# Two layers of gated cross-attention and mixture of experts: the exact maximum of each shift placed at the end of two engines' programs

### What is the reference?

```python
att = jnp.where(causal[None, None], att, -jnp.inf)
y = jnp.einsum('bhqk,bhkd->bhqd', jax.nn.softmax(att, axis=-1), v)
...
attc = jnp.einsum('bhqd,bhkd->bhqk', qc, kc) * scale
y = y + jnp.einsum('bhqk,bhkd->bhqd', jax.nn.softmax(attc, axis=-1), vc)
...
x = x + jnp.tanh(g_xattn[0]) * _L0_xattn_ref(_layernorm(x, axis=-1), ctx_512, ...)
x = x + jnp.tanh(g_ffn[0]) * _L0_ffn_ref(_layernorm(x, axis=-1), ...)
x = x + jnp.tanh(g_xattn[1]) * _L1_xattn_ref(_layernorm(x, axis=-1), ctx_512, ctx_512, ...)
x = x + jnp.tanh(g_ffn[1]) * _L1_ffn_ref(_layernorm(x, axis=-1), ...)
```

### What was edited?

On both engines the body of the exact maximum leaves the place of the choice. There a compare-and-branch goes to one of two labels: that of the body, or that of a short block with the increments, which follows at once and ends in a branch to the next block. The bodies are written after the last instruction of the usual program, each ending in a branch back; the usual program ends with a branch over all of them to the end. The work of either path is as before.

```diff
@@ VectorE @@
-            def choose_shift(F, i, groups):
+            def choose_shift(F, i):
                 spare_read(dve, (F, "count", i))
                 general = dve.value_load(flag[:], min_val=0, max_val=1)
                 calls = shift_calls(F, i)
-                done, n = slabs_before(F, i), len(jobs_before(F, i))
-                with dve.If(general == 1):
-                    wait_positive(dve, y_step, groups)
-                    m, k = done, n
-                    for a in calls:
...
-                with dve.Else():
-                    dve.sem_inc(slab_reduced, sum(SLABS[a] for a in calls))
-                    dve.sem_inc(max_ready, len(calls))
-                    dve.sem_inc(max_taken, len(calls))
+                n = len(jobs_before(F, i))
+                dve_from[F, i] = nc.cur_bb
+                dve.br_eq(general, 1, f"dve_max_{F + 1}_{i}", f"dve_bound_{F + 1}_{i}")
+                nc.switch_bb(f"dve_bound_{F + 1}_{i}", parent=dve_from[F, i])
+                dve.sem_inc(slab_reduced, sum(SLABS[a] for a in calls))
+                dve.sem_inc(max_ready, len(calls))
+                dve.sem_inc(max_taken, len(calls))
+                dve.br(f"dve_on_{F + 1}_{i}")
+                nc.switch_bb(f"dve_on_{F + 1}_{i}", parent=dve_from[F, i])
                 dve.wait_ge(max_taken, n + len(calls))
...
+            def exact_max(F, i, groups):
+
+                nc.switch_bb(f"dve_max_{F + 1}_{i}", parent=dve_from[F, i])
...
+                dve.br(f"dve_on_{F + 1}_{i}")
...
+            dve_last = nc.cur_bb
+            dve.br("dve_end")
+            for F, i, groups in branches:
+                exact_max(F, i, groups)
+            nc.switch_bb("dve_end", parent=dve_last)
@@ TensorE @@
-            def exact_max(F, i, last):
+            def max_branch(F, i):
 
                 spare_read(pe, (F, "count", i))
                 general = pe.value_load(flag[:], min_val=0, max_val=1)
                 calls = shift_calls(F, i)
+                pe_from[F, i] = nc.cur_bb
+                pe.br_eq(general, 1, f"pe_max_{F + 1}_{i}", f"pe_bound_{F + 1}_{i}")
+                nc.switch_bb(f"pe_bound_{F + 1}_{i}", parent=pe_from[F, i])
+                pe.sem_inc(slab_scored, sum(SLABS[a] for a in calls))
+                pe.sem_inc(max_turned, len(calls))
+                pe.br(f"pe_on_{F + 1}_{i}")
+                nc.switch_bb(f"pe_on_{F + 1}_{i}", parent=pe_from[F, i])
+
+            def exact_max(F, i, last):
+
+                nc.switch_bb(f"pe_max_{F + 1}_{i}", parent=pe_from[F, i])
+                calls = shift_calls(F, i)
                 done, n = slabs_before(F, i), len(jobs_before(F, i))
-                with pe.If(general == 1):
-                    wait_positive(pe, probs_ready, last)
...
-                with pe.Else():
-                    pe.sem_inc(slab_scored, sum(SLABS[a] for a in calls))
-                    pe.sem_inc(max_turned, len(calls))
+                wait_positive(pe, probs_ready, last)
...
+                pe.br(f"pe_on_{F + 1}_{i}")
...
-                    exact_max(F, i, last)
+                    max_branch(F, i)
+                    branches.append((F, i, last))
...
+            pe_last = nc.cur_bb
+            pe.br("pe_end")
+            for F, i, last in branches:
+                exact_max(F, i, last)
+            nc.switch_bb("pe_end", parent=pe_last)
```

More of the change, by code:

```diff
@@ L1008, in choose_shift @@
                     split(shift[a], shift_parts[a], shift_split[a])
+            def exact_max(F, i, groups):
+                nc.switch_bb(f"dve_max_{F + 1}_{i}", parent=dve_from[F, i])
+                calls = shift_calls(F, i)
+                done, n = slabs_before(F, i), len(jobs_before(F, i))
+                wait_positive(dve, y_step, groups)
+                m, k = done, n
+                for a in calls:
+                    per = SLABS[a] // (H * TT)
+                    for h in range(H):
+                        for t in range(TT):
+                            for part in range(per):
+                                dve.wait_ge(slab_scored, m + 1)
+                                cols = P * (t + 1) if a == SELF else (SLAB if part == 0 else S - SLAB)
+                                dve.tensor_reduce(slab_max[:, t, h, part:part + 1], slab(m)[:, 0:cols],
+                                                  AX.X, ALU.max).then_inc(slab_reduced, 1)
+                                m += 1
+                    dve.wait_ge(slab_reduced, m)
+                    dve.tensor_reduce(row_max[:], slab_max[:, :, :, 0:per], AX.X, ALU.max).then_inc(max_ready, 1)
+                    dve.wait_ge(max_turned, k + 1)
+                    dve.tensor_scalar(shift[a], slab(0)[0:H, 0:T], -1.0, None, ALU.mult)\
+                       .then_inc(max_taken, 1)
+                    k += 1
+                dve.br(f"dve_on_{F + 1}_{i}")
             def output(gg):
@@ L1199, in side @@
                 elif kind == "shift":
-                    choose_shift(F, i, groups)
+                    choose_shift(F, i)
+                    branches.append((F, i, groups))
                 elif kind == "yT":
@@ L1271, in side @@
                         dve.sem_inc(out_ready, 1)
+            dve_from = {}
+            branches = []
             groups = 0
@@ L1344, in exact_max @@
                 calls = shift_calls(F, i)
-                done, n = slabs_before(F, i), len(jobs_before(F, i))
-                with pe.If(general == 1):
-                    wait_positive(pe, probs_ready, last)
[L1348 to L1376, removed]
-                        for t in range(TT):
[L1378 to L1381, removed]
@@ new lines, in max_branch @@
+                nc.switch_bb(f"pe_on_{F + 1}_{i}", parent=pe_from[F, i])
+            def exact_max(F, i, last):
+                nc.switch_bb(f"pe_max_{F + 1}_{i}", parent=pe_from[F, i])
+                calls = shift_calls(F, i)
+                done, n = slabs_before(F, i), len(jobs_before(F, i))
+                wait_positive(pe, probs_ready, last)
+                m, k = done, n
+                for a in calls:
+                    k_op, q_op, _ = operands(F + 1, a)
+                    pe.wait_ge(q_placed[a], PLACE_Q * (job_number(F + 1, a) + 1))
+                    pe.wait_ge(k_placed[a], PLACE_K * (job_number(F + 1, a) + 1))
+                    per = SLABS[a] // (H * TT)
+                    for h in range(H):
+                        r, j = divmod(h, SLOTS)
+                        rows = slice(32 * r, 32 * r + 32)
+                        for t in range(TT):
+                            for part in range(per):
+                                if m - done >= 2:
+                                    pe.wait_ge(slab_reduced, m - 1)
+                                ps = slab(m)
+                                q = q_op[rows, j, t * P:t * P + P]
+                                if a == SELF:
+                                    pe.matmul(ps[:, 0:P * (t + 1)], q, k_op[rows, j, 0:P * (t + 1)],
+                                              start=True, stop=False, skip_group_check=True)
+                                    mm = pe.matmul(ps[:, P * t:P * (t + 1)], later_bf[:, 0, :], ident_bf[:],
+                                                   start=False, stop=True, skip_group_check=True)
+                                else:
+                                    for c0 in range(part * SLAB, min((part + 1) * SLAB, S), CHUNK):
+                                        c1 = min(c0 + CHUNK, S + S % 2)
+                                        mm = pe.matmul(ps[:, c0 - part * SLAB:c1 - part * SLAB], q,
+                                                       k_op[rows, j, c0:c1], start=True, stop=True,
+                                                       skip_group_check=True)
+                                mm.then_inc(slab_scored, 1)
+                                m += 1
+                    pe.wait_ge(max_ready, k + 1)
+                    for t in range(TT):
+                        mm = pe.transpose(slab(0)[0:H, t * P:t * P + P], row_max[:, t, :], ident[:])
+                    mm.then_inc(max_turned, 1)
+                    k += 1
+                    pe.wait_ge(max_taken, k)
+                pe.br(f"pe_on_{F + 1}_{i}")
@@ L1540, in side @@
                 spare_done(mm, use)
+            pe_from = {}
+            branches = []
             scored = 0
```

### What does the profiler show before the change?

The page is one execution under the profiler, slowest core; times in us unless marked ns, Lnnn a source line. Parts: engine busy times, 40 slices in busy tenths (PEclk is TensorE's granted clock), DMA queues, the critical chain, the costliest instruction groups (busy, mean ns, idle before and its releaser), DMA issues. The chain is left out here.

```text
span 700.7 us, 24052 instructions
## 1 busy us (share of the span) xinstructions
PE 564.9 (81%) x10635; PEld 319.6 (46%) x10635; DVE 337.3 (48%) x1034; ACT 505.4 (72%) x613; POOL 11.5 (2%) x32
## 2 busy tenths in 40 slices
PE   3669895889979898798677877888987989878756
PEld 2447552455534454344343444455543555334334
DVE  6551461466514865346615473158641675213243
ACT  2348796876789568888756987776687855999842
POOL 3000000000000000000000000000000000000000
PEclk9589998999999999899989999999999999999886
DMA  5374114002220041120400204000400004100000
GB/s 170 94 248 124 48 58 147 2 2 79 67 65 3 2 144 35 25 84 2 144 22 7 79 3 146 11 3 2 143 32 5 2 3 143 34 2 2 2 10 8
DMA packets 30204, 38.61 MB, mean 55 GB/s; under 512 B 10408, under 2 KB 26374, under 8 KB 30086
## 3 DMA queue, kind: packets, MB, share of 16 engines
q1 hardware_dynamic: 29510, 35.30, 15.4%
q0 software_dynamic: 576, 1.57, 0.7%
HBM read 6.77 MB, written 0.52 MB: 10 GB/s over the span
## 5 line engine op out<-in xcount | busy, mean ns | idle before, releaser
L753 ACT ACTIVATE probs<-score_ps 128x1536 f32<-128x1536 f32 (+1 forms) x448 | 432.0, 1010 | 119.7 <-PE score_ps L1302 101.9
L1335 PE MATMUL acc<-probs,vo 128*9 128x256 f32 (+1 forms) x3328 | 228.9, 392 | 21.7 <-issue 13.9
L1302 PE MATMUL score_ps<-qo,ko 32*128 32x256 f32 (+1 forms) x1664 | 108.3, 335 | 49.0 <-ACT probs L753 40.8
L1335 PEld LDWEIGHTS acc<-probs,vo 128*9 128x9 f32 (+1 forms) x3328 | 81.6, 92 | 100.8 <-issue 26.8
L1302 PEld LDWEIGHTS score_ps<-qo,ko 32*128 32x128 f32 (+1 forms) x1664 | 64.0, 186 | 124.6 <-ACT probs L753 88.7
L1390 PE MATMUL spare<-xT,w13T 128*32 128x256 f32 x1024 | 68.0, 383 | 10.6 <-DVE hidT L1222 5.5
L1016 DVE STREAM_TRANSPOSE turned<-acc 128x512 f32<-128x512 f32 x24 | 17.2, 716 | 102.0 <-PE acc L1335 97.4
L1390 PEld LDWEIGHTS spare<-xT,w13T 128*32 128x32 f32 x1024 | 29.1, 110 | 37.1 <-DVE hidT L1222 13.1
L1390 PE MATMUL spare<-w2T,hidT 128*32 128x128 f32 x1024 | 34.2, 274 | 3.6 <-DVE hidT L1228 3.6
L820 ACT ACTIVATE qp_self<-spare 128x512 f32<-128x512 f32 x32 | 19.0, 595 | 21.2 <-PE spare L1390 20.7
L1222 DVE SCALAR_TENSOR_TENSOR hidT<-qp_self,spare 128x512 f32<-128x512 f32 x32 | 22.0, 687 | 23.5 <-ACT qp_self L820 22.4
(11 more groups left out here) (191 smaller groups left out, 526.1 us busy)
## 6 DMA issues: line engine op xcount, KB each, us to landing
ko<-kp_cross SPq DMA_DIRECT2D x26, 800.5 KB, 5.8
raw<-in_L_ffn_w_weight SPq DMA_DIRECT2D x12, 256.0 KB, 3.1
qo<-qp_cross SPq DMA_DIRECT2D x24, 128.0 KB, 2.1
cx<-in_ctx SPq DMA_DIRECT2D x4, 384.0 KB
qo_self<-qp_self SPq DMA_DIRECT2D x12, 128.0 KB, 2.3
ko_self<-kp_self POOLq DMA_DIRECT2D x12, 128.0 KB, 2.8
qo<-zeros SPq DMA_DIRECT2D x8, 128.0 KB, 3.3
xs<-in_x SPq DMA_DIRECT2D x4, 128.0 KB, 2.6
```

Source lines behind the costliest of these rows:

```text
L753: act.activation(dst, src, ACT.Exp, scale=SCALE).then_inc(probs_ready, 1)
L1302: mm = pe.matmul(score_ps[0:keys, at:at + nq], k_op[rows, PAIR * g + n, kt * P:kt * P + keys], q_op[rows, PAIR * g + n, q0:T], start=(n == ...
L1335: mm = pe.matmul(acc[32 * i:32 * i + D + 1, T * n + q0:T * n + T], v_op[0:keys, kt, h, :], probs[0:keys, k % PROBS, at:at + nq], start=(kt ...
```

### What were the times without the change?

| | |
|---|---|
| time, median of 3 runs | 700.17 us (699.22 to 702.66) |
| the profiled execution, its time | 702.53 us |
| its span | 700.7 us |
| PE busy | 564.9 us (81%) |
| ACT busy | 505.4 us (72%) |
| DVE busy | 337.3 us (48%) |
| mean granted TensorE clock | 0.936 of full speed |

### Faster or slower?

| | before | after |
|---|---|---|
| time, median | 700.17 us (699.22 to 702.66) | 675.92 us (674.77 to 678.36) |
| profiled execution, time | 702.53 us | 677.07 us |
| its span | 700.7 us | 675.0 us |
| PE busy | 564.9 us | 551.9 us |
| ACT busy | 505.4 us | 505.4 us |

A forecast was written before the change was run, and what follows sets the result against it. ScalarE's exponentials, fed by TensorE, were taken to set the pace around the choices. 700.17 us less 12.5 (long gaps), less 2 (one-call sites), plus 2 (hidden by ScalarE's work) gave 687.7; predicted 688.0 us, range 684.0 to 697.0.

The forecast's parts named there:

- the long gaps are fetches from beyond the jump: TensorE behind each choice: waits for nothing shown, up to 6.00 us, were read as instruction fetch time growing with length jumped.
- each long gap falls to 0.90 us, the short one's length: TensorE behind the three choices of two calls: gaps of 6.0, 5.7 and 3.53 us shrink, giving 12.5 us.
- the choices of one call, with the shorter body, give about 2 us: TensorE at the one-call choices: shorter jumps removed there can give about 2 us more.
- ScalarE's work in hand hides about 2 us: ScalarE at some choices: it had a little work in hand, so perhaps 2 us of the gain isn't on the path.
- VectorE's own waits count for nothing: VectorE at the same choices: its 13.7 us shrinks too, but its product is needed only next phase, so nothing counted.
- The rival, that a branch makes the engine fetch anew even when its target is next: At nine choices: stalls stay, nine second fetches of 0.5 us bring 704.5 us; slower by over 0.5% had chance 0.05.

### Why the time fell, and why the prediction had only half of it

The main cause: before the change TensorE, at each of nine choices, took a branch across the written-out body of the exact maximum, and behind five of them it stood for 2.0 to 6.0 us while the instructions behind it were fetched. With TensorE's bodies alone moved to the end of its program the kernel took 677.79 us, against 700.17 us before and 675.92 us with both engines changed. With VectorE's alone moved it took 703.18 us. With the bodies in their old place but cut to one head of 16 it took 679.73 us, so it was the distance of the jump and not its form. The clock added to the cost: around the longest gap it averaged 0.71 for 8.4 us, against 1.00 after the change.

- **What was forecast.** 688.0 us in a range of 684.0 to 697.0, from three gaps behind the longest jumps (6.0, 5.7 and 3.53 us). The measured time is 675.92 us, under the range. Direction and main cause were right; the gain of 24.25 us was twice the 12.2 us forecast.
- **That the long gaps are fetches from beyond the jump: right.** In each of the five gaps from 2.04 to 6.00 us a packet moved in the queue of TensorE's instructions, and TensorE ran 1.2 to 1.8 us after its end. The short body took the gap of 6.00 us away. The four gaps of 0.82 to 1.59 us behind choices had no such packet, so they aren't shown to be fetches. The Trainium skill ("Runtime: NRT & Kernel Launch", section "Instruction fetch mechanics") says that a taken branch past the pages at hand stalls on a fetch; the trace agrees for the five long ones.
- **That each long gap falls to 0.90 us, the short one's length: nearly right.** The first vanished, the second became 0.59 us. Behind the third there was none, though ahead of that branch, where nothing is jumped, 1.60 us of waiting appeared. The stretches from each of these choices to the next gave 14.94 us, for 12.5 us reckoned.
- **That the choices of one call, with the shorter body, give about 2 us: wrong, the largest miss.** The stretches from these choices to the next, those ahead of the first phase among them, gave 10.8 us of the span: 3.78 us between the second choice and the third, 4.15 us between the eighth and the ninth, 1.77 and 1.18 us in two others. Part of it stood in the waits of before and was left out of the sum: of 24.7 us in which TensorE waited for nothing shown, the forecast counted the three long pieces and 2 us more. The pieces left out include 2.04 us at 46.65 us, 1.59 us at 42.10 us and 0.88 and 2.08 us at 525.74 and 528.87 us. A further 1.58 us at 201.49 us, behind the fourth choice, was listed as a wait for ScalarE, and was 0.69 us after the change. The clock is another part: between the second choice and the third the same 1,166 matmuls were busy for 57.4 us at a granted clock of 0.92 before, and for 53.9 us at 0.97 after.
- **That ScalarE's work in hand hides about 2 us: not borne out.** It stood for 5.88 us of a 6.00 us gap. When TensorE was stopped in the kernel after by eight loads of the flag at each of three places, 18.14 us of gaps made the kernel 23.5 us slower (699.44 us). No run shows a part that was hidden.
- **What no term stood for: the clock.** Around the 6.00 us gap the granted clock averaged 0.71 for 8.4 us, against 1.00 after the change. The mean clock of the kernel rose from 0.936 to 0.965, and the same matmuls were busy for 551.9 us instead of 564.9 us. The Trainium skill ("TensorE: Matmul & The Clock Gate", Part 1) says that an idle TensorE is gated to 1.2 GHz and a busy one gets 2.4 GHz; the trace agrees, and the stopped kernel showed 0.94, 0.92 and 0.95 in the stopped stretches for 1.00, 0.96 and 1.00. Not all of the 13.0 us is on the path. The spans differ by 25.7 us, and the gaps of TensorE without a releaser by 16.4 us (24.7 less 8.3); the gap at 201.49 us gives 0.9 us, and the clock is the likely owner of most of the 8.4 us left, which was only argued.
- **That VectorE's own waits count for nothing: right as far as the runs resolve it.** They shrank only from 13.7 us to 11.2 us, so even their cause is mostly something else than the jump.
- **The rival, that a branch makes the engine fetch anew even when its target is next: refuted.** The packets in the queue of TensorE's instructions fell from 94 to 86, though there was a branch more at each choice. Its price of 0.5 us a fetch stood in no row, and its sum comes to 704.7 us, not 704.5 us.

What stays open: why VectorE's half alone made the kernel 0.43% slower (interval 0.26 to 0.6%), why the short body in its old place left 3.8 us against the whole change (the intervals of the two overlap), and how the gain divides between gaps and clock.

### What carries over to other kernels?

A body that is seldom run and written out inside a long straight program can cost its owner time on the passes around it, even though none of it executes. Here it did so on the engine that fed the others (22.4 us of 24.25 us with TensorE's bodies alone moved), and not measurably on the other. Put it behind the end and branch out to it. In the profile such a cost is a gap with no releaser behind a branch, with a packet of that engine's instruction queue inside it; which queue that is shows when one engine's program alone is changed. When such gaps are summed, take all of them and not the longest alone, add what the clock loses behind each, and check for the engine downstream how long it really stood before taking anything off.

### What did the runs show of the hardware beyond that?

- A long gap had three parts. At the one of 3.53 us, from TensorE's branch at 434.0 us it was 1.1 us to the start of its instruction packet, the packet took 1.1 us, and the next matmul started 1.7 us after the packet's end. The packets in the five long gaps took 0.9 to 1.4 us, but one of the two in the gap of 5.71 us took 2.6 us.
- Crowded DMA queues seem to hold the fetch back: with the DMA engines 99.8% busy for 3.0 us the packet started 3.0 us after the branch, and with a data share of 2.5% to 3.8% 1.1 and 1.2 us after it (two choices). It isn't the main cost, as the gap of 3.53 us had operand transfers at 3.8% of the DMA engines. That the data held the fetch back was not tried by itself, and crowding doesn't stop instructions altogether: one packet came in at a data share of 94.4%.
- A fetch without a jump stopped TensorE as well: in the kernel after, the wait of 1.60 us ahead of a choice has an instruction packet that starts at 412.8 us and takes 0.9 us, and TensorE goes on 1.5 us after its end.
- The length of the gap wasn't in proportion to the body. By the code a slab is two matmuls, each with its weight load, and a wait, so the bodies on TensorE are some 320 instructions for a context call and 480 for both calls (an estimate from the code); single gaps behind the first were 0.8 to 2.1 us (0.88 and 2.08 us behind one choice), behind the second 3.5 to 6.0 us, and with a sixteenth of the body at most 1.5 us.
- Eight loads of a flag by TensorE made gaps of 4.90 to 7.32 us; the loads took 0.30 us in the median, but up to 1.10 us.
- Gaps and their aftermath cost more than the gaps: 18.14 us of gaps put into the kernel after cost 23.5 us.
